# Spectral layer and FP4 feed-forward on one core: some steps change engine, others change place

**Profiler page.** How to read it: one execution, slowest core, us unless ns; L and a number is a source line. 1 busy time by engine, 2 the same in 40 slices (tenths; PEclk the granted TensorE clock), 3 DMA queues, 4 the chain that set the end, 5 groups by cost and what they waited for, 6 DMA issues and landing times. The chain is left out here.

```text
span 958.9 us, 12892 instructions
## 1 busy us (share of the span) xinstructions
PE 934.9 (97%) x4334; PEld 700.7 (73%) x4334; DVE 649.0 (68%) x1101; ACT 416.1 (43%) x707; POOL 247.8 (26%) x202
## 2 busy tenths in 40 slices
PE   7999999999999999999999999999999999999994
PEld 6988888888878888888888887884566555555553
DVE  7978888988877665113321347567877787787786
ACT  5523333233334435223532345446437545545544
POOL 1400000001210002700360055004846443443444
PEclk9999999999999999999999999999999999999998
DMA  7222121025876001110210022121112102102002
GB/s 289 75 102 110 67 110 44 22 110 177 276 247 209 1 1 45 44 45 1 87 57 31 10 78 68 34 83 67 45 44 84 49 1 90 41 0 88 1 0 89
DMA packets 26593, 72.48 MB, mean 76 GB/s; under 512 B 2864, under 2 KB 5808, under 8 KB 25520
## 3 DMA queue, kind: packets, MB, share of 16 engines
q1 hardware_dynamic: 21936, 55.10, 15.9%
q0 software_dynamic: 4608, 16.78, 5.0%
HBM read 50.90 MB, written 20.97 MB: 75 GB/s over the span
## 5 line engine op out<-in xcount | busy, mean ns | idle before, releaser
L1479 DVE SCALAR_TENSOR_TENSOR praw<-ps,gus,praw 128x512 f32<-128x512 f32 x264 | 184.7, 746 | 46.0 <-PE ps L1808 44.4
L1209 DVE TENSOR_TENSOR hid<-act_h,hid 128x512 fp32r<-128x512 f32 x64 | 50.7, 792 | 182.7 <-ACT hid L815 182.7
L1629 PE MATMUL ps<-rhs,arena 128*128 128x512 f32 x416 | 162.1, 390 | 0.0
L1630 PE MATMUL ps<-rhs,arena 128*128 128x512 f32 x416 | 162.0, 389 | 0.0
L1631 PE MATMUL ps<-rhs,arena 128*128 128x512 f32 x416 | 161.9, 389 | 0.0
L1807 PE MATMUL ps<-x,gu 128*128 128x512 f16 x352 | 135.3, 384 | 1.4 <-DVE x L1424 1.2
L1808 PE MATMUL ps<-x,gu 128*128 128x512 f16 x352 | 133.4, 379 | 0.0
L809 ACT ACTIVATE act_h<-ps,consts 128x512 f32<-128x512 f32 x64 | 44.2, 690 | 193.0 <-PE ps L1631 189.7
L790 ACT ACTIVATE ev<-ps 128x512 f32<-128x512 f32 x96 | 56.9, 599 | 141.6 <-PE ps L1631 119.3
L1629 PE MATMUL ps<-arena 128*128 128x512 f32 (+1 forms) x224 | 113.1, 505 | 3.7 <-DVE arena L1136 1.7
L1629 PE MATMUL ps<-hid,arena 128*128 128x512 f32 x256 | 100.7, 393 | 2.4 <-ACT wrk L833 1.6
(11 more groups left out here) (203 smaller groups left out, 1707.3 us busy)
## 6 DMA issues: line engine op xcount, KB each, us to landing
raw_w<-w_d POOLq DMA_DIRECT2D x32, 512.0 KB, 5.2
stage<-xT_d SPq DMA_DIRECT2D x4, 1024.0 KB, 4.9
spill_t<-wrk SPq DMA_DIRECT2D x8, 512.0 KB, 3.1
spill_g<-ev SPq DMA_DIRECT2D x8, 512.0 KB, 3.7
spill_u<-wrk SPq DMA_DIRECT2D x8, 512.0 KB, 2.6
stage<-spill_t SPq DMA_DIRECT2D x4, 1024.0 KB, 6.4
stage<-spill_u SPq DMA_DIRECT2D x8, 512.0 KB, 3.6
stage<-spill_g SPq DMA_DIRECT2D x8, 512.0 KB, 4.5
```

The source lines that it names most:

```text
L1209: tt(hid[:, j % 2, 1], act_h[:, :], hid[:, j % 2, 0].bitcast(F32), ALU.subtract).then_inc(dve_b, VB.step(f"lo{j}"))
L1479: stt(acc(j, i), ps[:, bank[first][name, j, g]], gus[:, 2 * j + i, g:g + 1], acc(j, i), ALU.mult, ALU.add).then_inc(dve_c, VC.step(f"{name ...
L1629: nc.tensor.matmul(o, w_h, x_h, start=first, stop=False)
L1630: nc.tensor.matmul(o, w_h, x_l, start=False, stop=False)
```

**Old kernel.**

- median of 3 runs: 959.28 us (959.26 to 959.84)
- profiled execution: 960.75 us, its span 958.9 us
- busy, share of the span: TensorE 97%, VectorE 68%, ScalarE 43%, GpSimd 26%
- TensorE idle, 0 to 40 us: 5.26 us
- TensorE idle, 100 to 300 us: 1.62 us
- TensorE idle, 580 to 600 us: 0.81 us
- TensorE idle, 640 to 680 us: 2.30 us
- last product's end to the end of the span: about 12 us
- granted TensorE clock, mean: 0.995

**Task.**

```python
x_hat = fft(x)
attn  = cumsum(conj(fft(x @ Wq)) * fft(x @ Wk) * fft(x @ Wv), axis=-2)
x_hat = x_hat + attn
s, target = fft(x @ Ws), fft(x @ Wt)
t_args = conj(s) * x_hat
h = relu([t_args.real, t_args.imag] @ W1 + b1) @ W2 + b2          # 1024 -> 2048 -> 1024
x_hat = x_hat + target * complex(h) - s * t_args
x = layernorm(x + real(ifft(x_hat)))
gate, up = split(x @ dequant_fp4(gate_up))                        # 512 -> 2 x 1408
y = (silu(gate) * up) @ dequant_fp4(down)                         # 1408 -> 512
x = layernorm(x + y / rms(y))
```

**Modification.**

1. The FFN scales are converted (`gus`) behind the loop over the five weights, not behind the first weight's spectra.
2. In the last `pair` VectorE makes the first hidden rest ahead of `t_r`, and the rest of a folded weight goes from there to the pair's end.
3. The spectra of the last MLP tile (t = NT - 1, two halves) are made by VectorE, not GpSimd. Their 17 steps stand behind places 1, 2, 4, 5 and 6. In the first FFN tile the first product of the spectra, too, goes from GpSimd to VectorE.
4. Down decoding ends at place 13 instead of 14 of the last MLP tile, with two blocks in place 9; the last block's rest is made at place 14, not behind the tile.
5. At the seams of the FFN tiles ScalarE rounds two of the four rows ahead of `silu`, not one.
6. The norms of the first three row blocks at the very end go from GpSimd to ScalarE, which applies scale and bias; GpSimd makes the bias. ScalarE's copy of block 2 comes ahead of the last square.

```diff
-POOL_C = {1: Z_SHARED[:2], 2: Z_SHARED[2:5], ...}
+POOL_C = {1: Z_SHARED[1:2], 2: Z_SHARED[2:5], ...}
-DVE_C_LATE = {2: ["zr0"], ...}
+DVE_C_LATE = {1: ["zrr0"], 2: ["zr0"], ...}
-GU_CONVERT, DN_DECODE, DN_SPLIT = 3, 4, 5
+Z_VECTOR_AT = {1: Z_VECTOR[:4], 2: Z_VECTOR[4:9], 4: Z_VECTOR[9:13], 5: Z_VECTOR[13:15], 6: Z_VECTOR[15:]}
+DN_DECODE = {4: [0], 5: [1], 6: [2], 7: [3], 8: [4], 9: [5, 6], 10: [7], 11: [8], 12: [9], 13: [10]}
+DN_LAST = {j: blocks[-1] for j, blocks in DN_DECODE.items()}
...
-    act += ["rhi0", f"silu{NI - 1}", "rhi1", "rhi2", "rhi3", f"hi{NI - 1}"]
+    act += ["rhi0", "rhi1", f"silu{NI - 1}", "rhi2", "rhi3", f"hi{NI - 1}"]
...
 # GpSimd
-            spectra(NT - 1, Z_STEPS)
+            pool.wait_ge(pool_b, GB.at(NT - 2, Z_STEPS[-1]))
+            pool.sem_inc(pool_b, GB.size)
...
             for s in range(KT - 1):
                 pool.wait_ge(fin_rstd, s + 1)
-                if s == 2:
-                    pool.wait_ge(fin_add, 1)
-                nc.gpsimd.tensor_scalar(y_c[:, s], y_c[:, s], mv[:, s, 0:1], rstd[:, s:s + 1], ALU.subtract, ALU.mult
-                                        ).then_inc(fin_norm, 1)
+                nc.gpsimd.tensor_scalar(ssum[:, s:s + 1], mv[:, s, 0:1], rstd[:, s:s + 1], -1.0, ALU.mult, ALU.mult
+                                        ).then_inc(fin_shift, 1)
...
 # ScalarE
                     spectral_hi(w, range(1, KT))
-                    if w == 0:
-                        act.wait_ge(ld_cst, 64)
-                        nc.scalar.activation(gus[:, :], gus16[:, :], ACT.Copy, scale=1.0 / X_SCALE).then_inc(gu_scaled, 1)
...
+            act.wait_ge(ld_cst, 64)
+            nc.scalar.activation(gus[:, :], gus16[:, :], ACT.Copy, scale=1.0 / X_SCALE).then_inc(gu_scaled, 1)
             act.wait_ge(w_sum, W_MADE)
...
-                for ks in (range(1), range(1, KT)):
+                for ks in (range(2), range(2, KT)):
...
+            def row_norm_last(s):
+                act.wait_ge(fin_shift, s + 1)
+                if s == 2:
+                    act.wait_ge(fin_add, 1)
+                nc.scalar.activation(y_c[:, s], y_c[:, s], ACT.Identity, bias=ssum[:, s:s + 1], scale=rstd[:, s:s + 1]
+                                     ).then_inc(fin_norm, 1)
+
             for s in range(KT):
+                if s == KT - 1:
+                    act.wait_ge(fin_rr, 3)
+                    nc.scalar.activation(y_c[:, 2], ps[:, 2], ACT.Copy, scale=rstd[:, 2:3]).then_inc(fin_copy, 1)
                 row_square(s)
-            act.wait_ge(fin_rr, 3)
-            nc.scalar.activation(y_c[:, 2], ps[:, 2], ACT.Copy, scale=rstd[:, 2:3]).then_inc(fin_copy, 1)
             for s in range(KT):
                 row_deviation(s)
+                if s:
+                    row_norm_last(s - 1)
...
 # VectorE
-                weights_at("s_ir")
+                if (t, p) == (NT - 1, 1):
+                    hidden_lo(0, 0)
+                else:
+                    weights_at("s_ir")
...
-                if (t, p) == (NT - 1, 1):
-                    hidden_lo(0, 0)
...
                 tt(W[3], W[3], xi, ALU.add).then_inc(dve_a, did("ux_i"))
+                if (t, p) == (NT - 1, 1):
+                    weights_at("s_ir")
...
             def last_beside(j):
-                if 0 <= j - DN_SPLIT < NI - 1:
-                    low_dn(j - DN_SPLIT)
+                for name in Z_VECTOR_AT.get(j, ()):
+                    vector_spectrum(name)
+                if j - 1 in DN_LAST:
+                    low_dn(DN_LAST[j - 1])
                 extra(NT - 1, DVE_EXTRA.get(j, []))
-                if 0 <= j - DN_DECODE < NI:
-                    decode_dn(j - DN_DECODE)
+                for i in DN_DECODE.get(j, ()):
+                    decode_dn(i)
+                    if i != DN_LAST[j]:
+                        low_dn(i)
```

More of the change, by code:

```diff
@@ L161 @@
 Z_SHARED = [n for n in Z_STEPS if n[:-1] in ("z_rr", "z_ii", "z_ri", "z_ir", "z_i", "zu_i")]
-POOL_C = {1: Z_SHARED[:2], 2: Z_SHARED[2:5], 3: Z_SHARED[5:6], 5: Z_SHARED[6:9], 6: Z_SHARED[9:]}
+POOL_C = {1: Z_SHARED[1:2], 2: Z_SHARED[2:5], 3: Z_SHARED[5:6], 5: Z_SHARED[6:9], 6: Z_SHARED[9:]}
 BETWEEN = (2, 5, 6)
@@ L169 @@
 DVE_C_EARLY[NI] = [n for n in DVE_C_EARLY[NI] if n not in ("stat3", "aggr3")]
-DVE_C_LATE = {2: ["zr0"], 3: ["zur0", "zfix0"], 5: ["zlo0"], 6: ["zr1", "zur1"], 7: ["zlo1"]}
+DVE_C_LATE = {1: ["zrr0"], 2: ["zr0"], 3: ["zur0", "zfix0"], 5: ["zlo0"], 6: ["zr1", "zur1"], 7: ["zlo1"]}
 DVE_C_END = ["stat3", "aggr3"]
-GU_CONVERT, DN_DECODE, DN_SPLIT = 3, 4, 5
+Z_VECTOR = [f"{z}{p}" for p in range(2) for z in ("z_rr", "z_ii", "z_ri", "z_ir", "z_i", "z_r", "zu_i", "zu_r", "fix_i")
+            if z != "fix_i" or p == 0]
+Z_VECTOR_AT = {1: Z_VECTOR[:4], 2: Z_VECTOR[4:9], 4: Z_VECTOR[9:13], 5: Z_VECTOR[13:15], 6: Z_VECTOR[15:]}
+GU_CONVERT = 3
+DN_DECODE = {4: [0], 5: [1], 6: [2], 7: [3], 8: [4], 9: [5, 6], 10: [7], 11: [8], 12: [9], 13: [10]}
+DN_LAST = {j: blocks[-1] for j, blocks in DN_DECODE.items()}
 GU_DECODE = {12: range(1), 13: range(1, 4), 14: range(4, 8), NH: range(8, NI)}
@@ L186, in b_names @@
         act += [f"relu{j}", f"hi{j}"] + (["tev2", "tev3"] if j == 0 else []) + ACT_EXTRA.get(j, [])
-        dve += ["zr0", "zur0", "zfix0"] if j == 4 else ["zr1", "zur1"] if j == 8 else []
+        dve += ["zrr0", "zr0", "zur0", "zfix0"] if j == 4 else ["zr1", "zur1"] if j == 8 else []
         dve += [f"lo{j}"] + DVE_EXTRA.get(j, [])
@@ L330, in build @@
         end_silu, end_hi = sem("end_silu"), [sem("end_hi0"), sem("end_hi1")]
-        fin_copy, fin_add = sem("fin_copy"), sem("fin_add")
+        fin_copy, fin_add, fin_shift = sem("fin_copy"), sem("fin_add"), sem("fin_shift")
         end_mul, end_lo = [sem("end_mul0"), sem("end_mul1")], [sem("end_lo0"), sem("end_lo1")]
         row_std, row_rstd, row_norm = sem("row_std"), sem("row_rstd"), sem("row_norm")
+        z_dve = sem("z_dve")
         fold, fold_hi, prep_b = sem("fold"), sem("fold_hi"), sem("prep_b")
@@ L443, in build, with vector_step, half_done @@
         halves = [slice(c * TT // 2, (c + 1) * TT // 2) for c in range(2)]
+        def vector_step(name):
+            return Z_VECTOR.index(name) + 1
+        def half_done(t, p):
+            if isinstance(t, int) and t == NT - 1:
+                return z_dve, vector_step(("fix_i0", "zu_r1")[p])
+            return pool_b, GB.at(t, Z_DONE[p])
         block = ctx.enter_context(nc.Block())
@@ L529, in b_tile @@
                 beside(0)
-                sp.wait_ge(pool_b, GB.at(t, Z_DONE[0]))
+                sp.wait_ge(*half_done(t, 0))
                 load_ug(t - 1, 1)
                 beside(1)
-                sp.wait_ge(pool_b, GB.at(t, Z_DONE[1]))
+                sp.wait_ge(*half_done(t, 1))
                 load_next()
@@ L631, in spectrum @@
                         pool.wait_ge(dve_b, VB.at(t, "zfix0"))
+                    if t is NT and p == 0:
+                        pool.wait_ge(dve_b, VB.at(t - 1, "zlo1"))
                     if p == 0:
@@ L636, in spectrum @@
                 elif name[:-1] == "z_ii":
+                    if t is NT and p == 0:
+                        pool.wait_ge(act_b, AB.at(t, "tev1"))
+                        pool.wait_ge(ld_g, (t - 1) * 32 + 16)
+                        pool.wait_ge(st_x1[3], stored(t - 1))
                     tt(m1, gi, Ti, ALU.mult).then_inc(pool_b, did())
@@ L640, in spectrum @@
                 elif name[:-1] == "z_ir":
+                    if t is NT and p == 0:
+                        pool.wait_ge(dve_b, VB.at(t, "zrr0"))
                     tt(Tr, gi, Tr, ALU.mult).then_inc(pool_b, did())
@@ L840, in zhi @@
             def zhi(t, p):
-                act.wait_ge(pool_b, GB.at(t, f"zu_i{p}" if t is NT else Z_DONE[p]))
                 if t is NT:
+                    act.wait_ge(pool_b, GB.at(t, f"zu_i{p}"))
                     act.wait_ge(dve_b, VB.at(t, Z_MADE[p]))
+                else:
+                    act.wait_ge(*half_done(t, p))
                 act.wait_ge(pe_b, PB.at(t - 1, "ifft3"))
@@ L923, in gate_up_values, with down_high @@
                                          ACT.Copy, scale=FP4_BIAS).then_inc(prep_gu, 1)
[L925 to L931, removed]
+            def down_high(i):
+                act.wait_ge(wide_dn, i + 1)
+                act.wait_ge(pe_b, PB.at(NT - 1, f"w2_{i}"))
+                nc.scalar.activation(arena[:, dn_slot(i), 0], wide[:, :], ACT.Copy).then_inc(high_dn, 1)
             def decoded_values(j):
                 gate_up_values(j)
-                down_high(j)
+                if j - 1 in DN_LAST:
+                    down_high(DN_LAST[j - 1])
+                for i in DN_DECODE.get(j, ())[:-1]:
+                    down_high(i)
             mlp(NT - 1, True, lambda t: transposed_hi(lambda k: 6 + k % 2, pe_b, lambda n: PB.at(t, n), AB, act_b),
@@ L950, in first_part @@
                     if first and j < 2:
-                        act.wait_ge(*((prep_gu, NI) if i == 0 else (prep_dn, NI)))
```

(53 more changed lines are left out.)

**Predicted.** TensorE was taken to bound the kernel, at 97% of the span. The terms 1.0 + 0 + 0.7 + 0.7 + 0.5 + 1.0 + 3.0 = 6.9 us were taken as 6.5: 959.3 - 6.5 = 952.8 us, range 950.6 to 956.0.

**Effect.** New time over old: 0.9926, so faster.

| | before | changed |
|---|---|---|
| median | 959.5 us (4 runs, 959.26 to 959.84) | 952.3 us (4 runs, 952.12 to 952.49) |
| ratio, 95% interval | | 0.9926 (0.991 to 0.9942) |
| profiled execution, its span | 960.75 us, 958.9 us | 952.49 us, 950.7 us |
| GpSimd busy | 26% | 23% |

The kernel is 7.2 us faster; 952.8 us was predicted.

What follows compares the result with a forecast made beforehand.

Steps and rivals of the forecast that it cites:

- three norms in a row on GpSimd: End of the kernel: GpSimd's three norms take 6.19 us; on ScalarE the third can end near 952.4, about 3.0 us less.
- the wait moves: 0: Seam to the MLP: TensorE's 1.62 us wait for the first hidden rest passes to the second hidden rest; gain 0.
- the spectra of the last MLP tile: Last MLP tile: TensorE idles 0.81 us where VectorE works slowly beside GpSimd's spectra; VectorE taking the 17 steps gains 0.7 us.
- The down decoding one place sooner: Last MLP tile: rounding of the transposes starts about 1.2 us earlier, which removes a 0.68 us wait; counted as 0.7 us.
- One product fewer on GpSimd: FFN: removes TensorE's wait of 0.49 us; counted as 0.5 us.
- The second row rounded ahead of silu: FFN seams: removes a wait of 0.33 us at each of three seams, 1.0 us together.
- The scales behind the weights: Start: ScalarE's 3.07 us wait for the scales goes, and VectorE's 1.08 us wait, which held TensorE; about 1.0 us less.

**Why the time was predicted and one step of the way was wrong.**

The spans, cut where the same products of TensorE start, in us. The first two columns are two executions of the kernel before; the fourth is the changed kernel with only the order of the first hidden rest put back.

| stretch | before | before, 2nd | changed | order put back | predicted gain |
|---|---|---|---|---|---|
| start to the product ahead of the MLP's first hidden rows | 286.08 | 286.39 | 285.80 | 286.00 | 1.0 |
| to place 8 of its first tile | 43.34 | 41.54 | 43.32 | 41.71 | 0 |
| to place 9 of its last tile | 276.84 | 276.80 | 275.36 | 275.41 | 0.7 |
| to the first down product of the FFN | 56.16 | 56.13 | 55.12 | 55.12 | 0.7 |
| to two FFN places behind it | 13.34 | 13.35 | 12.56 | 12.57 | 0.5 |
| to the last FFN tile, with the seams | 196.39 | 196.38 | 195.32 | 195.32 | 1.0 |
| to the last product | 73.69 | 73.45 | 73.66 | 73.69 | |
| behind the last product | 13.06 | 13.06 | 9.56 | 9.48 | 3.0 |

The stretch behind the last product became 3.5 us shorter, the largest part of the 7.2 us. The prediction had said that three norms in a row on GpSimd, 6.19 us together, hold the end, and that on ScalarE they end about when VectorE's own does. That is shown: with only these three norms given back to GpSimd the kernel took 955.34 us where it took 952.2 and 952.3 us in other sets, and 12.85 instead of 9.56 us passed from the start of the last product to the end. ScalarE's norm takes 0.80 us. With ScalarE's copy of one block put back behind the last square, the stretch was 10.05 us: that is the predicted 3.0 us less than the 13.06 us before, by the engine alone. The other 0.5 us is the earlier copy, which lets the statistics of its block start sooner, and which the sum did not count.

The Trainium skill, GPSIMD Engine Reference, section 4.1 "Engine selection", calls an elementwise operation with one input on GpSimd roughly line-rate and one with two inputs about twice as slow as VectorE. Here the norm, with one tile and two values per partition as inputs, took 2.08 us on GpSimd and on VectorE 0.55 us, or 0.72 to 0.98 us beside a working GpSimd, so the measurement decides against that rule for this form.

The step that failed is "the wait moves: 0". VectorE now makes the rest of the MLP's first hidden rows ahead of the step `t_r` of the last pair; the prediction said that TensorE's wait of 1.62 us ahead of those rows would only move to the second ones. But the new order costs 1.7 us: with this order alone the kernel before took 960.62 instead of 958.95 us, and without it the changed kernel took 950.4 us, where it took 952.2 and 952.3 us with it in other sets. Two things were wrong in the step. First, the wait of 1.62 us was taken from one trace as if it always stood there. In that execution VectorE could pass the store of u only 8.2 us after its issue; in a second one, after 6.3 us, there was no wait at all, and its span was 957.1 us instead of 958.9. The wait was missing, too, in both traces of the changed kernel that had the old order. Second, only VectorE's own 0.6 us were moved in thought. The new place puts a wait for ScalarE's rounding (1.0 to 1.8 us in the traces) ahead of the pair's last steps, the squares of ScalarE come 1.8 us later, they stand ahead of its second relu, and the second hidden rest ends the chain. The chain now begins at a product of TensorE and no longer at the store: in all seven traces with the new order the wait is 1.58 or 1.59 us, while VectorE passed the store 6.2 to 6.9 us after its issue. No trace has the new order with a store as late as 8.2 us, so what it does then is not shown.

Three steps were right in mechanism and too small. For the spectra of the last MLP tile 0.7 us were counted and 1.4 us came; with only them back on GpSimd the waits were back and the kernel took 953.6 us. VectorE's operations took 1.32 instead of 0.28 us and 1.77 instead of 0.68 us while GpSimd worked. The Trainium skill, SBUF — State Buffer, section "Who interferes with whom", has the two engines share one pair of ports under a lock that is held for a whole instruction; these rows agree: the VectorE step of 1.32 us began 0.05 us behind a GpSimd product of 1.29 us and ended 0.08 us behind it. The down decoding one place sooner, predicted at 0.7 us for a wait of 0.68 us, was worth 1.0 us, and its stretch grew by 1.0 us again when it was put back. One product fewer on GpSimd, predicted at 0.5 us for a wait of 0.49 us, came with 0.8 us less; no run puts it back alone. The mis-sized term is the same in all: idle time was taken as time lost. At the wait of 0.76 us that came back with the spectra, 1.03 us were lost: 0.16 us of the wait hide under the modelled end of the product before, and the first product after it took 0.11 us longer.

The second row rounded ahead of silu was predicted at 1.0 us and gave 1.1 us. With this, the decoding's place and the hidden rest's order all put back, the kernel took 952.27 us beside 952.19. In its trace the decoding's stretch is 1.0 us longer, the one with the seams 0.8 us, and the one with the hidden rest 1.8 us shorter. The seams themselves are 1.0 us longer there; the products between them ran 0.3 us faster in that execution, why is not known. Only the trace, cut by stretch, could say so.

The scales behind the weights were predicted at 1.0 us; the stretch up to the MLP shrank by 0.3 and 0.6 us against the two traces of before. The wait changes with the execution. ScalarE could begin to convert the scales 12.3 us behind the first weight's first product in one trace of the kernel before, and VectorE then idled 1.08 us; in the other it was 11.3 us and VectorE did not idle. With only the conversion put back (952.87 us) it was 11.9 us, and 0.66 us idle. How much the median gains by it is not settled, as the intervals overlap.

So the forecast of 6.5 us came near the 7.2 us because two errors cancelled, which is luck: in the traces the gains are 8.1 to 8.4 us, 1.6 to 1.9 us more than forecast, and a loss of 1.7 to 1.8 us was not seen. Between the second trace of the kernel before (957.1 us) and the changed kernel's (950.7 us) that leaves 6.4 us; the medians of the sets differ by 7.0 and 7.2 us. Executions of one kernel lie over 1 us apart (958.24 to 960.75 us before, 951.9 to 953.03 us changed), and where the last half microsecond lies these traces do not settle.

**What to carry to other kernels.**

A wait that the profile shows once, behind a DMA, may be an accident of that execution: look at a second trace before a move is priced by it. When an operation that waits for another engine is put earlier in an engine's order, its wait goes ahead of everything behind it; follow that to the other engines and back, not only the operation's own duration. Cut two traces at the same products and subtract: it shows a loss that the total hides under the gains, and it counts a wait at what it really costs.

**What the runs showed of the hardware that was not expected.**

- GpSimd's norm of a 128 x 512 tile (subtract, multiply) took 2.08 us, longer than its sum of two such tiles, 1.26 us.
- The first product on a weight came between 8.2 and 9.5 us, with the same instructions ahead of it.
- TensorE's granted clock differed in the first 22 us between executions. Of the changed kernel one had 0.72 from 8 to 14 us, behind an idle time of 2.40 us; another had 1.00 there, idled 2.15 us ahead of the second weight and then had 0.62 from 16 to 19 us (1.00 is 2.4 GHz, and part of such a stretch ran at 1.2 GHz). In the second the third weight's first product came at 23.78 instead of 22.90 us, so that the clock took what the scales' new place could give. The windows of the two, 8 to 14 us and 16 to 19 us, in the columns span, busy time of PE, PEld, DVE, ACT and POOL, granted clock, DMA share and GB/s:

```profile
8.00:14.00 6.00, 4.96 (x30) 5.00 (x31) 5.72 (x15) 2.77 (x8) 0.00 (x0) 0.72 1.03 430
16.00:19.00 3.00, 2.69 (x23) 2.49 (x22) 2.91 (x5) 2.28 (x4) 2.10 (x1) 1.00 1.03 382
```

```profile
8.00:14.00 6.00, 5.72 (x47) 5.75 (x48) 5.53 (x15) 2.25 (x6) 0.00 (x0) 1.00 0.99 404
16.00:19.00 3.00, 2.56 (x13) 2.56 (x14) 2.90 (x6) 2.02 (x4) 2.36 (x1) 0.62 1.03 384
```
